# Expert weights fetched and split in the expert stage, largest expert first

## The edit

No weights are loaded or split in the sequence steps. After the ranks are known, VectorE orders the experts by their number of 128-row units (ties by number), so that `place[e]` is the rank of expert e; GpSimd turns that into `placed`, the expert at each place. The weights of the expert at place 0 are loaded from then on, those of the other seven once the rows of tiles 0 and 1 have been gathered, with two transfers of 1 MB under way at a time. Four chunks are split after the routing, and the other 28 in the steps of tiles 0 to 10, three and two in turn. Wide tiles stand in the order of places, and TensorE waits in its wide steps for the chunks of the place that can come next. The table of tiles is computed after the gather's rows are known, and is larger: both the expert and its place are kept for each tile. The steps of the wide tiles are unrolled on ScalarE and VectorE; TensorE keeps a loop. The warming products read another buffer.

```diff
-IN_LOOP = B * 3 // 2
+FIRST = 4
+SHARES = (3, 2, 3, 2, 3, 2, 3, 2, 3, 2, 3)
...
-        def split_here(i, n):
-
-            first = 6 * i + 3 * (n // 2)
-            return (first, first + 1) if n % 2 == 0 else (first + 2,)
+        def share(tile):
+            t = tile[0]
+            if not isinstance(t, int) or t >= len(SHARES):
+                return ()
+            return range(FIRST + sum(SHARES[:t]), FIRST + sum(SHARES[:t + 1]))
...
-            wide_last = (PAIRS - 3) // 2 * 2
+            wide_last = (len(SHARES) - 1) // 2 * 2 if wide_loop else 2
             single_first = (PAIRS + 2) // 2 * 2
             single_last = (TILES - 3) // 2 * 2
             peeled(0, 2)
-            looped(2, wide_last, False)
+            if wide_loop:
+                looped(2, wide_last, False)
             peeled(wide_last, single_first)
...
-            def load_raw(i, n):
-
-                e = half_num(i, n)
-                into = weights32[:, bass.ds((2 * num(i, n) + BEHIND) * CHUNK, 2 * CHUNK)]
-                if n % 2 == 0:
-                    sp.dma_start(into.rearrange("p (c d) -> p c d", c=DC),
-                                 w1_rows[bass.ds(e * DC * P, DC * P), :].rearrange("(c p) d -> p c d", p=P)
-                                 ).then_inc(raw_in[n % 2], 16)
-                else:
-                    sp.dma_start(into.rearrange("p (c d) -> p c d", c=HC),
-                                 w2_rows[bass.ds(e * HC * P, HC * P), :].rearrange("(c p) d -> p c d", p=P)
-                                 ).then_inc(raw_in[n % 2], 16)
+            def load_raw(k):
+                e = sp.value_load(placed[0:1, k:k + 1], min_val=0, max_val=E - 1)
+                if k > 0:
+                    sp.wait_ge(raw_in[0], 16 * k)
+                into = weights32[:, (4 * k + BEHIND) * CHUNK:(4 * k + 2 + BEHIND) * CHUNK]
+                sp.dma_start(into.rearrange("p (c d) -> p c d", c=DC),
+                             w1_rows[bass.ds(e * DC * P, DC * P), :].rearrange("(c p) d -> p c d", p=P)
+                             ).then_inc(raw_in[0], 16)
+                if k > 0:
+                    sp.wait_ge(raw_in[1], 16 * k)
+                into = weights32[:, (4 * k + 2 + BEHIND) * CHUNK:(4 * k + 4 + BEHIND) * CHUNK]
+                sp.dma_start(into.rearrange("p (c d) -> p c d", c=HC),
+                             w2_rows[bass.ds(e * HC * P, HC * P), :].rearrange("(c p) d -> p c d", p=P)
+                             ).then_inc(raw_in[1], 16)
...
-                    if real(i, n + 1):
-                        sp.wait_ge(raw_in[(n + 1) % 2], 16 * half_num(i, n + 1))
-                        load_raw(i, n + 1)
 
             over_sequences(step)(sp)
 
+            sp.wait_ge(placed_ok, 1)
+            load_raw(0)
             sp.wait_ge(dispatch_ok, 1)
             sp.dma_start(rows_dram[:, D:ROW].rearrange("(b p) d -> p b d", p=P),
                          beside[:, :, :]).then_inc(dispatch_out, 16)
+            sp.wait_ge(gathered[0], 16 * units_of_parity_through((0, 0, 0, False)))
+            sp.wait_ge(gathered[1], 16 * units_of_parity_through((1, 0, 1, False)))
+            for k in range(1, E):
+                load_raw(k)
...
+            pool.wait_ge(at_place_ok, 1)
+            pool.tensor_tensor(at_place[:, :, :], at_place[:, :, :],
+                               cst[0:1, IOTA:IOTA + E].unsqueeze(1).to_broadcast([1, E, E]),
+                               ALU.mult).then_inc(placed_step, 1)
+            for step_done, width in ((1, 4), (2, 2), (3, 1)):
+                pool.wait_ge(placed_step, step_done)
+                pool.tensor_tensor(at_place[:, :, 0:width], at_place[:, :, 0:width], at_place[:, :, width:2 * width],
+                                   ALU.add).then_inc(placed_step, 1)
+            pool.wait_ge(placed_step, 4)
+            pool.tensor_copy(placed[:, :].unsqueeze(2), at_place[:, :, 0:1]).then_inc(placed_ok, 1)
...
             def split_high(q):
 
-                if not isinstance(q, int) or q >= BEHIND:
+                act.wait_ge(raw_in[q % 4 // 2], 16 * (q // 4 + 1))
+                if q >= BEHIND:
                     act.wait_ge(wlo_ok, q - BEHIND + 1)
                 nc.scalar.copy(part_chunk(q, 0), raw_chunk(q)).then_inc(whi_ok, 1)
...
-                if real(i, n):
-                    act.wait_ge(raw_in[n % 2], 16 * (half_num(i, n) + 1))
-                    if real(i, n - 1):
-                        act.wait_ge(raw_in[(n - 1) % 2], 16 * (half_num(i, n - 1) + 1))
-                    split_high(split_here(i, n)[0])
...
-                    for q in split_here(i, n)[1:]:
-                        split_high(q)
...
-            act.wait_ge(raw_in[0], 16 * B // 2)
-            act.wait_ge(raw_in[1], 16 * B // 2)
-            for q in range(IN_LOOP, CHUNKS - 4):
+            for q in range(FIRST):
                 split_high(q)
 
-            act.wait_ge(experts_ok, 1)
+            act.wait_ge(experts_ok, 4)
...
-                if isinstance(t, int) and t < 2:
-                    for q in (CHUNKS - 4 + 2 * t, CHUNKS - 3 + 2 * t):
-                        split_high(q)
+                for q in share(tile):
+                    split_high(q)
...
-                if real(i, n):
-                    for q in split_here(i, n):
-                        split_low(q)
...
-            then(nc.vector.tensor_tensor_scan(pair_end, twos, all_pairs[:, :], 0.0, ALU.add, ALU.min))
-            then(nc.vector.tensor_tensor(paired[:, :], pair_end, pair_start, ALU.subtract))
-            nc.vector.tensor_scalar(wide_base[:, :], pair_start, float(ROWS), None, ALU.mult).then_inc(route_step, 1)
+            then(nc.vector.tensor_copy(parts_f[:, 0:2, :], parts_i[:, :, :]))
+            then(nc.vector.scalar_tensor_tensor(out=size_key[:, :], in0=units, scalar=float(E),
+                                                in1=cst[:, IOTA:IOTA + E], op0=ALU.mult, op1=ALU.subtract))
+            then(nc.vector.tensor_tensor(larger[:, :, :], size_key[:, :].unsqueeze(1).to_broadcast([P, E, E]),
+                                         size_key[:, :].unsqueeze(2).to_broadcast([P, E, E]), ALU.is_gt))
+            then(nc.vector.tensor_tensor(ahead_of[:, :, :, :],
+                                         larger[:, :, :].unsqueeze(1).to_broadcast([P, 2, E, E]),
+                                         parts_f[:, 1:3, :].unsqueeze(2).to_broadcast([P, 2, E, E]), ALU.mult))
+            nc.vector.tensor_reduce(ahead_sum[:, :, :], ahead_of[:, :, :, :], AX.X, ALU.add).then_inc(place_ok, 1)
+            dve.wait_ge(place_ok, 1)
+            nc.vector.tensor_tensor(at_place[:, :, :], place[0:1, :].unsqueeze(1).to_broadcast([1, E, E]),
+                                    cst[0:1, IOTA:IOTA + E].unsqueeze(2).to_broadcast([1, E, E]),
+                                    ALU.is_equal).then_inc(at_place_ok, 1)
+            nc.vector.tensor_scalar(wide_base[:, :], pair_start, float(PAIRS), float(ROWS),
+                                    ALU.min, ALU.mult).then_inc(route_step, 1)
+            steps += 1
+            then(nc.vector.tensor_scalar(room[:, :], pair_start, -1.0, float(PAIRS), ALU.mult, ALU.add))
+            then(nc.vector.scalar_tensor_tensor(out=paired[:, :], in0=room[:, :], scalar=0.0, in1=twos,
+                                                op0=ALU.max, op1=ALU.min))
             nc.vector.tensor_scalar(wide_rows[:, :], paired[:, :], float(ROWS), None, ALU.mult).then_inc(route_step, 1)
-            steps += 2
+            steps += 1
...
+            then(nc.vector.tensor_tensor(pair_end[:, :], pair_start, paired[:, :], ALU.add))
+
+            def ended(first, count, ends):
+                return nc.vector.tensor_tensor(
+                    tile_ge[:, first:first + count, :],
+                    cst[0:1, IOTA:IOTA + count].unsqueeze(2).to_broadcast([1, count, E]),
+                    ends[0:1, :].unsqueeze(1).to_broadcast([1, count, E]), ALU.is_ge)
+
+            ended(0, PAIRS, pair_end[:, :]).then_inc(route_step, 1)
+            steps += 1
+            then(ended(PAIRS, SINGLES, single_end))
+            then(nc.vector.tensor_reduce(tile_count[:, :], tile_ge[:, :, :], AX.X, ALU.add))
+            then(nc.vector.tensor_scalar(tile_count[:, :], tile_count[:, :], float(E - 1), None, ALU.min))
+
+            numbers = cst[0:1, IOTA:IOTA + E]
+            for low, high, found, given in ((0, PAIRS, place[0:1, :], numbers), (PAIRS, TILES, numbers, place[0:1, :])):
+                here = tile_ge[:, low:high, :]
+                shape = [1, high - low, E]
+                then(nc.vector.tensor_tensor(here, tile_count[:, low:high].unsqueeze(2).to_broadcast(shape),
+                                             found.unsqueeze(1).to_broadcast(shape), ALU.is_equal))
+                then(nc.vector.tensor_tensor(here, here, given.unsqueeze(1).to_broadcast(shape), ALU.mult))
+            then(nc.vector.tensor_reduce(tile_other[:, :], tile_ge[:, :, :], AX.X, ALU.add))
```

(63 more changed lines are left out.)

## What the kernel has to compute

```python
# x, ctx: (16, 128, 256); router_w (256, 8); w1 (8, 256, 1024); w2 (8, 1024, 256)
x = x + tanh(g_xattn) * retention(layernorm(x), ctx, ctx)       # 16 heads of 16, rotary, decay mask
logits = layernorm(x) @ router_w
probs = softmax(logits); weights, idx = top_k(probs, 2); weights /= sum(weights)
h   = gelu(layernorm(x) @ w1[e] + b1[e])                        # for each of 8 experts e
out = h @ w2[e] + b2[e]
x = x + tanh(g_ffn) * sum over the token's two experts of weights * out
```

## Where the time went without the edit

| what | value |
|---|---|
| time, median of 3 | 421.42 us |
| profiled execution: its time, its span | 420.28 us, 418.5 us |
| mean granted clock of TensorE, share of full speed | 0.869 |
| busy over the span: TensorE, VectorE, ScalarE, GpSimd | 344.0, 307.8, 202.5, 197.0 us |
| sequence stage, routing, expert stage, about | 0 to 145, 145 to 165, 165 to 418.5 us |
| hidden products of tiles 2 and 3 begin, in the chain of waits | 197.69 and 208.57 us |
| bytes moved by DMA | 38.22 MB |

### One profiled run, no edit

One profiled execution on the slowest core, in us unless ns is written; L12 is line 12 of the kernel. 1 busy time (PEld: TensorE's weight loads), 2 busy tenths in 40 slices (PEclk: granted clock), 3 DMA queues, 4 the chain that ended last, 5 costly groups with the idle time before them and its releaser, 6 DMA issues.

```text
span 418.5 us, 10654 instructions
## 1 busy us (share of the span) xinstructions
PE 344.0 (82%) x3087; PEld 257.3 (61%) x3112; DVE 307.8 (74%) x739; ACT 202.5 (48%) x399; POOL 197.0 (47%) x203
## 2 busy tenths in 40 slices
PE   0477589869778618679999999999999999999970
PEld 0355467647566414367777777777777766667740
DVE  1899999999997599477667777777667666657650
ACT  1798888798878330254333333333333323434320
POOL 0567666756765401510555555544544445434231
PEclk9996956585867555889999999999999999999996
DMA  7627557567557110210333322322222223231311
GB/s 260 249 63 236 184 186 239 179 176 244 168 168 218 56 8 0 79 28 2 53 53 51 47 46 48 51 43 46 50 46 49 39 40 52 42 50 26 40 20 20
DMA packets 30429, 38.22 MB, mean 91 GB/s; under 512 B 5216, under 2 KB 26848, under 8 KB 30272
## 3 DMA queue, kind: packets, MB, share of 16 engines
q1 hardware_dynamic: 22912, 27.43, 20.6%
q0 software_dynamic: 7488, 10.43, 15.5%
HBM read 28.32 MB, written 9.52 MB: 90 GB/s over the span
## 4 chain that ended last, share of the span: by engine, by line
PE 55%; DVE 13%; DMA 11%; issue 8%; ACT 4%; POOL 4%; SPq 1%; DVEq 1%; POOLq 1%; ACTq 0%
PE bank L1088 25%; PE bank L1113 23%; DMA context<-ctx_in 5%; PE bank L1073 2%; POOL masked L465 2%; PE bank L994 2%; DMA x_rows<-seq_in 2%; DMA seq_in<-x_rows,gather_row 2%; DVE raw L838 2%; DVE weights L700 1%; ACT weights L540 1%; ACT masked L547 1%; DMA gate<-gates_in_ 1%; PE bank L1021 1%; DMA out_rows<-context,scatter_row 1%
## 5 line engine op out<-in xcount | busy, mean ns | idle before, releaser
L606 ACT ACTIVATE raw<-bank,b1c 128x256 f32<-128x256 f32 (+1 forms) x192 | 72.9, 431 | 140.9 <-PE bank L1088 140.1
L1088 PE MATMUL bank<-rotary,weights 128*128 128x256 bf16 (+1 forms) x1152 | 118.2, 258 | 4.8 <-DVE rotary L882 4.3
L520 POOL DMA_INDIRECT out_rows<-context,scatter_row x39 | 64.5, 1653 | 117.3 <-DVE context L924 107.9
L1088 PEld LDWEIGHTS bank<-rotary,weights 128*128 x1152 | 100.4, 99 | 23.0 <-issue 7.0
L492 POOL DMA_INDIRECT seq_in<-x_rows,gather_row x39 | 44.1, 1131 | 38.8 <-DVE scatter_row L860 19.3
L1113 PE MATMUL bank<-weights,kq 128*128 x308 | 51.4, 324 | 0.9 <-issue 0.2
L914 DVE TENSOR_TENSOR context<-bank,raw 128x256 f32<-128x256 f32 x39 | 15.2, 421 | 48.1 <-PE bank L1113 47.4
L1113 PE MATMUL bank<-weights,masked 128*128 x293 | 49.0, 324 | 0.8
L700 DVE TENSOR_TENSOR weights<-weights (+1 forms) x32 | 42.8, 1362 | 4.5 <-ACT weights L540 4.5
L1113 PEld LDWEIGHTS bank<-weights,kq 128*128 128x128 bf16 x320 | 31.0, 98 | 19.7
L475 POOL TENSOR_TENSOR kq<-rotary,kq 128x512 bf16<-128x512 f32 x16 | 19.9, 1241 | 47.0 <-ACT kq L564 47.0
(11 more groups left out here) (123 smaller groups left out, 469.7 us busy)
## 6 DMA issues: line engine op xcount, KB each, us to landing
weights<-w_in SPq DMA_DIRECT2D x16, 1024.0 KB, 6.3
seq_in<-x_in SPq DMA_DIRECT2D x16, 128.0 KB, 4.4
context<-ctx_in SPq DMA_DIRECT2D x16, 128.0 KB, 5.1
out_rows<-seq_in SPq DMA_DIRECT2D x16, 128.0 KB, 1.7
x_rows<-seq_in SPq DMA_DIRECT2D x16, 128.0 KB, 1.9
raw<-b_in_ SPq DMA_DIRECT2D x1, 1024.0 KB, 9.1
cst<-const_in_ SPq DMA_DIRECT2D x1, 736.5 KB, 4.6
seq_in<-x_rows,gather_row POOLq DMA_INDIRECT x39, 2.9
```

Of the source, the lines that this page charges most:

```text
L520: pool.indirect_dma_start(out=out, out_offset=bass.IndirectOffsetOnAxis(ap=scatter_row[:, unit:unit + 1], axis=0), in_=yout[side], in_offs ...
L606: last = nc.scalar.activation(act32[:, c * ROWS:c * ROWS + n], h_ps[pair][:, c % 2 * ROWS:c % 2 * ROWS + n], ACT.Gelu, bias=b1c[:, bass.ds ...
L1088: last = nc.tensor.matmul(h_ps[c // 2][:, c % 2 * ROWS:c % 2 * ROWS + rows], weights[:, bass.ds(e * (8 * CHUNK) + d * 2 * CHUNK + c // 2 * ...
```

## Timing with the edit

Run time went down by 3.5%.

The changed kernel takes 405.44 us (median of 4 runs, 404.51 to 406.39) against 420.35 us (418.25 to 421.43) on the same chip: a ratio of 0.9651, 95% interval 0.9601 to 0.9701. A later set of runs on another occasion gave 408.80 against 418.85 us, ratio 0.9728 (0.9685 to 0.9771). The change makes the kernel 2 to 4% faster.

What follows compares the result with a forecast made beforehand. The prediction took VectorE as nearly full in the sequence stage, with TensorE next, and TensorE as bounding the expert stage. Its sum was 421 - 16 + 2 + 1 + 2 = 410 us, 8 times in 10 between 401 and 420.

Steps and rivals of the forecast that it cites:

- VectorE as the limit of the sequence stage: Sequence stage: VectorE nearly full, 36.89 of 40 us, splits 2.2 us per sequence; without them a sequence shortens by about 1.0 us.
- The weight loads: Sequence stage: the loads of the weights also leave this stage; no size given.
- the stage's 16 us: Sequence stage: about 1.0 us saved per sequence, so 16 us over 16 sequences.
- TensorE as the next limit, at a low clock: Sequence stage without splits: TensorE limits next with 6.8 us per sequence at granted clock 0.63; waits between engines stay.
- Routing, 1 us for the order by size: Routing: ordering the experts by size adds about 1 us.
- The first tile, 2 us later: Before first normalisation: larger, moved tile table (3 to 4 us) uses up VectorE's 1.72 us idle, delaying the tile about 2 us.
- The expert stage, 2 us for VectorE at 10.7 of 10.9 us: Expert stage, TensorE-bound: moved chunks add 3.0 us to VectorE's 7.7 per tile; just fits, small waits, 2 us added.
- The rival: Expert stage: VectorE can't fill 98% of a tile; eleven tiles grow 1.5 to 2 us, 427 us; slower by over 1%: 0.08.

## Review

### Why the prediction was right, and where it was not

The forecast was 410 us, between 401 and 420; the kernel took 405.44 us, and 408.80 in a later set of runs. The main cause of the gain: the weight splits left a sequence stage in which VectorE was full, for an expert stage in which VectorE had 3 us spare in each tile of 10.9. The stage ended 20.1 us earlier (124.7 instead of 144.85 us), 16.9 us in a second profile of the changed kernel (128.0). With VectorE's 24 subtractions alone put back it ended at 138.3 us and the kernel took 420.4 us.

**VectorE as the limit of the sequence stage.** Right. The forecast read it from 36.89 of 40 us busy and 2.2 us of splits per sequence. VectorE's half of the splits alone, put back, gives back 13.6 of the 20.1 us; ScalarE's half alone 6.2 us, or 2.9 from the later end of the changed kernel's stage. The term was mis-sized: 1.0 us per sequence was forecast, 1.26 measured (20.1 / 16), 1.05 in the second profile. One figure beside it was a slip: without the splits VectorE was said to have 7.1 us of work per sequence, but 36.89 us over five sequences less 2.2 is 5.2. The changed kernel has 5.6 (83.54 us in the 100 us from 20 to 120, 15 sequences). So what would be left of a sequence rested on TensorE's 6.8 us and on waits between the engines, which had no size.

**The weight loads.** This is the step that was missed. The forecast said of them only that they also leave the stage, and gave them no price. With the sixteen loads put back and no split in the stage, it ended at 133.4 us and the kernel took 417.1 us. That is 8.7 us: x and context rows land a median of 4.4 and 5.0 us after issue beside weight traffic and 2.0 and 2.1 us without it, and their slot is freed only by a store that comes late. The row was there to be read: in the chain of waits of the kernel before, from 20 to 120 us, context transfers have 22.4 us. From 60 to 92 us alone they don't appear in it. The two costs overlap (8.7 and at most 16.9 us alone, 20.1 together), so only bounds can be given: the loads are worth 3.3 us with the splits in place and 8.7 without them, the splits 11.5 us with the loads in place and up to 16.9 without them. That the stage's 16 us came out near is in part luck: with the loads left in place the splits alone are worth 11.5 us, and the term without a price made up for the rest.

**TensorE as the next limit, at a low clock.** Partly. In two profiles of the changed kernel the same work up to 100 us took as long at a granted clock of 0.87 as at 0.96, so TensorE wasn't the limit there. In the last sequences it was in one of them: at 1.00 granted the stage ended at 124.7 us, at 0.66 at 128.0, and at 0.86, with only later transfers reordered, at 124.2.

**Routing, 1 us for the order by size.** Right: 20.1 us became 20.9.

**The first tile, 2 us later.** The mechanism was right and the size near: 1.8 us in one profile, 1.3 in the other. The forecast was that the larger tile table would use up the 1.72 us in which VectorE idled for the gather, and delay the tile by the rest. In the second profile of the changed kernel VectorE works 3.0 us on the table before its four splits, goes on with no wait for the gather, and the tile is 1.3 us later: from the table of rows to the first hidden product 11.4 us instead of 10.1. In the first profile the gather comes in later still. It starts behind the gate rows' write, 0.6 us later, and GpSimd's instruction for it takes 2.95 us; VectorE waits 0.52 us, and the stretch is 11.9 us. (Four more profiles, of the kernels with loads or splits put back, have such a wait too, 0.46 to 0.54 us.) With the gate rows written first it is 11.4 us as well, so the order of the writes costs half a microsecond at most.

**The expert stage, 2 us for VectorE at 10.7 of 10.9 us.** Nearly right, 2.8 us. In the changed kernel tiles stay 10.9 us apart from 204 to 269 us, with VectorE at 38.4 to 38.6 of 40 us (96%): so full a VectorE cost TensorE nothing there. Time is lost at two places. One step, 13.0 us long, comes while the weights are under way and a gather takes 7.6 us instead of 2.9: VectorE idles 2.41 us for it and is then late with the rows and with a chunk. Another, 11.9 us, waits for the last chunk to be split. With one weight transfer at a time instead of two the first stall moved to two later steps (12.6 and 12.7 us) inside the longer time of the transfers, and the kernel took 407.0 against 408.8 us, no difference clear of the spread. The stalls that are more than a wait for a split chunk were seen only while these transfers ran; whether a VectorE with time to spare would hide them wasn't tried. The Trainium skill, "DMA: Bandwidth & Descriptors", section "Issuing engines are not separate DMA queues", says that transfers started by different engines run on the same 16 DMA engines and interleave. The trace agrees: the gathers are issued by GpSimd, the weights by SyncE, and a gather goes from 2.9 to 7.6 us, of which about 1 us is GpSimd's own instruction (1.99 instead of 1.06 us).

The rival, a VectorE that can't be filled so far and tiles grown by 1.5 to 2 us, didn't come true: two of eleven were longer. What the order by size or the unrolled wide steps are worth by themselves was not tried.

### What to carry to other kernels

Work that is hidden in one stage is worth moving when its engine is full there and has time in another: VectorE went from 94 to 84 of 100 us in the first and from 28 to 38 of 40 in the second, and the kernel gained 2 to 4%. Price the transfers that move along too, and read the chain of waits over the whole stage, since a DMA that closes it only in some steps is missed in a short window. Where a small gather will share the DMA engines with 1 MB transfers, expect it to land later and ask which tile then waits. Profile the changed kernel twice before its marks are used as a base: here they differ by 3.3 us, half of what one of the experiments measured, and only the second profile shows what holds the first tile.

### What the runs showed of the hardware

- VectorE's subtractions slow GpSimd. The power of a 128x1 operand takes 1,278 ns in the sequence stage before, 1,196 ns with VectorE's half of the splits alone put back, 1,155 ns with both halves, and 571 to 572 ns in the changed kernel, with the loads alone and with ScalarE's half alone. The Trainium skill, "SBUF — State Buffer", section "Who interferes with whom", says that VectorE and GpSimd share a pair of ports that one instruction holds exclusively. The six kernels agree with a conflict of these two engines and no other; that it is the port, none of them shows.
- GpSimd's gather instruction takes 1.0 to 1.4 us in most places. In the changed kernel's two profiles and those of the five kernels made from it, all sixteen that took 1.9 us or more (up to 3.27) ran while VectorE was subtracting chunks; two others took 1.0 us beside the same work. What the difference is, no run here shows.
- The granted clock differed between two runs of the same program at the same place: 1.00 and 0.66 from 100 to 125 us, and the stage ended 3.3 us later at 0.66. A difference of 0.87 to 0.96 from 20 to 100 us was worth nothing.
- The same subtraction of 128x1024 takes 1.38 us in the sequence stage before, 1.46 and 1.59 us there with the constant table as its source, and 1.22 us on average in the changed kernel.
